# All score banks seeded with the mask by the scalar engine, the stacks' upper half copied by GpSimd, and a new order of attention's steps

## The edit

1. `SC[1]` and `SC[2]` are seeded like `SC[0]`: after the exp of a bank ScalarE writes `[0, mask]` for each of its two heads into it (`seed`, 128x256 bf16), and the QK matmul adds to that. TensorE keeps the mask matmul for the very first unit only. There are thus 24 `mask` steps in a sequence where there were 8.
2. The copy of `RA` into the high half of `STK` goes from ScalarE to GpSimd (8 a sequence; the prologue keeps it on ScalarE).
3. `flip` waits for the exp alone, with one semaphore for each bank.
4. The step lists of the four engines are rewritten, and so is where the steps of the next phase stand beside the last sequence.

```diff
-        s_chain, s_tick, s_sptick = sem("s_chain"), sem("s_tick"), sem("s_sptick")
+        s_chain, s_tick, s_sptick, s_pooltick = (sem(f"s_{x}") for x in ("chain", "tick", "sptick", "pooltick"))
...
-        ou_full, ou_free, pr_full = sem("ou_full"), sem("ou_free"), sem("pr_full")
+        ou_full, ou_free = sem("ou_full"), sem("ou_free")
+        pr_full = [sem(f"pr_full{i}") for i in range(3)]
...
         SCALAR_STEPS = steps("""
-            flip.0 at.0 stack.0.0.0 stack.0.0.1 score.3 score.4 mask.1 score.5 turn.0.0.0.0 at.1 flip.3
...
+            at.0 turn.0.0.0.0 flip.0 score.3 mask.3 turn.0.0.0.1 score.4 score.5 mask.4 turn.0.0.1.0 at.1 mask.5
+            flip.3 score.6 score.7 turn.0.0.1.1 mask.6 mask.7 score.8 mask.8 vals.0 turn.0.1.0.0 pv.0 flip.6
...
         GPSIMD_STEPS = steps("""
-            rope.0.1 stats rope.1.0 rope.1.1 next-rope.0.0
+            stack.0.0.0 stack.0.0.1 rope.0.1 stack.0.1.0 stack.0.1.1 stats rope.1.0 stack.1.0.0 stack.1.0.1
+            rope.1.1 stack.1.1.0 stack.1.1.1 next-rope.0.0
         """)
...
+                elif kind == "stack":
+                    f, w, t = a
+                    wait_alone(pool, s_rr, b * 4 + (2 * f + w + 3), s_pooltick)
+                    pf, pw, pb = (1 - f, 1, b - 1 + f) if w == 0 else (f, 0, b)
+                    use = ("turn", pf, pw, t, 1)
+                    wait_alone(pool, fr_full[fr(use)], pb * 12 + ((14 + USES[use]) // 2 + 1), s_pooltick)
+                    dst = STK[:, t, :, 0:2, :] if w == 0 else STK[:, t, :, 0:4:2, :]
+                    nc.gpsimd.tensor_copy(dst, RA[:, t, :, :].unsqueeze(2).to_broadcast([P, HH, 2, HD])).then_inc(s_hi, 1)
...
-                    ins.then_inc(pr_full if j == 0 else sc_free[j], 1)
+                    ins.then_inc(pr_full[j], 1)
                 elif kind == "mask":
-                    u, = a
-                    act.wait_ge(pr_full, b * 8 + (u + 1))
-                    nc.scalar.copy(SC[0][:, :].rearrange("p (h n) -> p h n", h=4),
-                                   maskb[:, :].unsqueeze(1).to_broadcast([P, 4, P])).then_inc(sc_free[0], 1)
+                    n, = a
...
+                    u, j = n // 3, n % 3
+                    act.wait_ge(pr_full[j], b * 8 + (u + 1))
+                    if j == 0:
+                        nc.scalar.copy(SC[0][:, :].rearrange("p (h n) -> p h n", h=4),
+                                       seed[:, P:2 * P].unsqueeze(1).to_broadcast([P, 4, P])).then_inc(sc_free[0], 1)
+                    else:
+                        nc.scalar.copy(SC[j][:, :].rearrange("p (h n) -> p h n", h=2),
+                                       seed[:, :].unsqueeze(1).to_broadcast([P, 2, 2 * P])).then_inc(sc_free[j], 1)
...
                         pr = 2 * (u % 4) + j - 1
-                        nc.tensor.matmul(bank[:, :].rearrange("p (h n) -> p h n", h=2),
-                                         QT[:, hf, pr, P:S], KTT[:, hf, pr, :, :], start=True, stop=False)
-                        ins = nc.tensor.matmul(
-                            bank[:, :].rearrange("p (h n) -> p h n", h=2)[:, :, P:S], identb[:, :],
-                            maskb[:, :].unsqueeze(1).to_broadcast([P, 2, P]), start=False, stop=True)
+                        ins = nc.tensor.matmul(bank[:, :].rearrange("p (h n) -> p h n", h=2),
+                                         QT[:, hf, pr, P:S], KTT[:, hf, pr, :, :], start=opens, stop=not opens,
+                                         skip_group_check=not opens)
+                        if opens:
+                            ins = nc.tensor.matmul(
+                                bank[:, :].rearrange("p (h n) -> p h n", h=2)[:, :, P:S], identb[:, :],
+                                seed[:, P:2 * P].unsqueeze(1).to_broadcast([P, 2, P]), start=False, stop=True)
...
-                    if j == 0:
-                        pe.wait_ge(pr_full, b * 8 + (u + 1))
-                    else:
-                        pe.wait_ge(sc_free[j], b * 8 + (u + 2))
+                    pe.wait_ge(pr_full[j], b * 8 + (u + 1))
...
+    SCALAR_BESIDE = {
+        "pv.0": "norm.0", "mask.9": "norm.1", "mask.13": "high.0", "score.18": "high.1",
+        "score.22": "norm.2", "score.23": "high.2", "pv.7": "norm.3",
+        "end.at.0": "codes.0 high.3 norm.4 norm.5", "end.at.1": "high.4 codes.1 codes.2 high.5",
+    }
```

More of the change, by code:

```diff
@@ L124, in attention_phase @@
         rope = sb("rope", [P, 4, TPB, HD])
-        maskb = sb("maskb", [P, P], BF16)
+        seed = sb("seed", [P, 2 * P], BF16)
         identb = sb("identb", [P, P], BF16)
@@ L161, in attention_phase @@
         TENSOR_STEPS = steps("""
[L162 to L171, removed]
+            flip.0 proj.0.1.0 score.3 flip.1 at.0 score.4 turn.0.0.0.0 proj.0.1.1 flip.2 score.5 o.0.0 turn.0.0.0.1
@@ new lines, in attention_phase @@
+            o.0.1 flip.3 turn.0.0.1.0 score.6 at.1 flip.4 turn.0.0.1.1 proj.0.2.0 score.7 flip.5 score.8 o.1.0
+            o.1.1 proj.0.2.1 turn.0.1.0.0 pv.0 flip.6 turn.0.1.0.1 out.0 score.9 turn.0.1.1.0 flip.7 pv.1 flip.8
+            turn.0.1.1.1 score.10 out.1 score.11 flip.9 xt.0 score.12 xt.1 flip.10 pv.2 score.13 proj.1.0.0 flip.11
+            score.14 out.2 proj.1.0.1 flip.12 flip.13 score.15 pv.3 score.16 flip.14 proj.1.1.0 score.17 flip.15
+            out.3 flip.16 score.18 score.19 proj.1.1.1 turn.1.0.0.0 flip.17 score.20 pv.4 turn.1.0.0.1 turn.1.0.1.0
@@ L172, in attention_phase @@
+            flip.18 out.4 turn.1.0.1.1 score.21 proj.1.2.0 pv.5 flip.19 turn.1.1.0.0 score.22 proj.1.2.1 flip.20
+            out.5 score.23 turn.1.1.0.1 turn.1.1.1.0 flip.21 flip.22 pv.6 turn.1.1.1.1 next-proj.0.0.0 out.6
+            next-score.0 flip.23 next-proj.0.0.1 pv.7 next-score.1 next-score.2 out.7
         """)
         VECTOR_STEPS = steps("""
-            flip.1 score.3 flip.2 stack.0.0.0 at.0 score.4 score.5 o.0.1 stack.0.0.1 rope.0.1 score.6 at.1
-            score.7 score.8 stats flip.4 flip.5 norm o.1.1 stack.0.1.0 stack.0.1.1 score.9 out.0 turn.0.1.0.0
@@ L176, in attention_phase @@
[L176 to L180, removed]
@@ L181, in attention_phase @@
-            out.7
+            stack.0.0.0 score.3 at.0 stack.0.0.1 rope.0.1 score.4 flip.1 flip.2 score.5 o.0.1 stats at.1 score.6
+            score.7 flip.4 norm score.8 stack.0.1.0 o.1.1 flip.5 stack.0.1.1 turn.0.1.0.0 out.0 score.9
+            turn.0.1.0.1 flip.7 turn.0.1.1.0 score.10 turn.0.1.1.1 flip.8 out.1 score.11 xt.0 score.12 flip.10 xt.1
+            score.13 flip.11 score.14 out.2 rope.1.0 score.15 score.16 flip.13 flip.14 score.17 out.3 stack.1.0.0
+            score.18 stack.1.0.1 rope.1.1 flip.16 score.19 flip.17 score.20 out.4 stack.1.1.0 score.21 flip.19
@@ L182, in attention_phase @@
+            score.22 stack.1.1.1 turn.1.1.0.0 flip.20 score.23 out.5 turn.1.1.0.1 turn.1.1.1.0 flip.22 turn.1.1.1.1
+            out.6 next-score.0 flip.23 next-rope.0.0 next-score.1 out.7 next-score.2
         """)
         SCALAR_STEPS = steps("""
-            flip.0 at.0 stack.0.0.0 stack.0.0.1 score.3 score.4 mask.1 score.5 turn.0.0.0.0 at.1 flip.3
-            turn.0.0.0.1 turn.0.0.1.0 score.6 score.7 mask.2 score.8 stack.0.1.0 turn.0.0.1.1 stack.0.1.1 vals.0
-            pv.0 flip.6 turn.0.1.0.0 turn.0.1.0.1 score.9 pv.1 mask.3 turn.0.1.1.0 turn.0.1.1.1 flip.9 pv.2
@@ new lines, in attention_phase @@
+            flip.3 score.6 score.7 turn.0.0.1.1 mask.6 mask.7 score.8 mask.8 vals.0 turn.0.1.0.0 pv.0 flip.6
+            turn.0.1.0.1 turn.0.1.1.0 score.9 pv.1 turn.0.1.1.1 mask.9 score.10 xt.0 flip.9 mask.10 score.11 xt.1
+            pv.2 mask.11 score.12 score.13 mask.12 score.14 flip.12 mask.13 mask.14 score.15 score.16 pv.3 mask.15
+            mask.16 score.17 flip.15 mask.17 score.18 turn.1.0.0.0 mask.18 pv.4 turn.1.0.0.1 turn.1.0.1.0 score.19
+            score.20 flip.18 turn.1.0.1.1 mask.19 score.21 pv.5 turn.1.1.0.0 mask.20 vals.1 score.22 turn.1.1.0.1
@@ L192, in attention_phase @@
+            turn.1.1.1.0 mask.21 flip.21 pv.6 turn.1.1.1.1 score.23 mask.22 mask.23 next-score.0 next-mask.0 pv.7
+            next-score.1 next-score.2 next-mask.1 next-mask.2
         """)
         GPSIMD_STEPS = steps("""
-            rope.0.1 stats rope.1.0 rope.1.1 next-rope.0.0
+            stack.0.0.0 stack.0.0.1 rope.0.1 stack.0.1.0 stack.0.1.1 stats rope.1.0 stack.1.0.0 stack.1.0.1
+            rope.1.1 stack.1.1.0 stack.1.1.1 next-rope.0.0
         """)
@@ L206, in attention_phase @@
         """)
+        GPSIMD_PROLOGUE = steps("""
+            stats rope.1.0 rope.1.1 next-rope.0.0
+        """)
         SCALAR_PROLOGUE = steps("""
@@ L209, in attention_phase @@
             stack.1.1.1 turn.1.0.0.0 turn.1.0.0.1 turn.1.0.1.0 turn.1.0.1.1 vals.1 turn.1.1.0.0 turn.1.1.0.1
-            turn.1.1.1.0 turn.1.1.1.1 next-score.0 next-score.1 next-mask.0 next-score.2
+            turn.1.1.1.0 turn.1.1.1.1 next-score.0 next-mask.0 next-score.1 next-score.2 next-mask.1 next-mask.2
         """)
@@ L302, in gpsimd @@
```

(77 more changed lines are left out.)

## The program it belongs to

```python
x = L0_attn_x                                   # 8 sequences of 256 tokens, 512 features
x = x + _L0_attn_ref(_layernorm(x), wq, wk, wv, wo)      # 32 heads of 16, rotary, causal
x = x + _L0_ffn_ref(_layernorm(x), ...)                  # silu(x Wg) * (x Wu), then Wd; int4 weights
x = x + _L1_attn_ref(_layernorm(x), ...)                 # token mixing by powers of a gate, plus an ffn
x = x + _L1_ffn_ref(_layernorm(x), ...)                  # 8 experts of rank 16, the top 2

# inside _L0_attn_ref
scores = jnp.einsum('bqhd,bkhd->bhqk', q, k) * scale
scores = jnp.where(causal[None, None], scores, jnp.finfo(scores.dtype).min)
probs = jax.nn.softmax(scores, axis=-1)
out = jnp.einsum('bhqk,bkhd->bqhd', probs, v).reshape(b, s, d)
return out @ wo
```

## The kernel as it stood

| what | value |
|---|---|
| median of three runs | 1389.02 us (1386.71 to 1389.09) |
| profiled execution, its own time | 1386.13 us |
| its span in the profile | 1384.3 us |
| busy share of the span: PE, DVE, ACT, POOL | 95%, 65%, 56%, 26% |
| granted TensorE clock, mean | 0.992 |
| chain that ended last, shares of the span | PE 76%, DVE 13%, ACT 5%, issue 3%, POOL 1%, DMA 1% |
| attention lies at | about 0 to 520 us |

### Its profile

How to read it: one execution, slowest core, us unless ns; L and a number is a source line. 1 busy time by engine, 2 the same in 40 slices (tenths; PEclk the granted TensorE clock), 3 DMA queues, 4 the chain that set the end, 5 groups by cost and what they waited for, 6 DMA issues and landing times.

```text
span 1384.3 us, 22301 instructions
## 1 busy us (share of the span) xinstructions
PE 1322.0 (95%) x8113; PEld 1096.2 (79%) x8113; DVE 894.3 (65%) x1645; ACT 773.9 (56%) x1579; POOL 356.5 (26%) x263
## 2 busy tenths in 40 slices
PE   6899999999999978999999999999999999999996
PEld 5788888888888756788788787777888888888885
DVE  5988888888888877756866877767522232223445
ACT  4888787877878786656656766632211221223332
POOL 3111000101000105666666776501110120110000
PEclk8999999999999999999999999999999999999998
DMA  4100000000000113001201300100010010000001
GB/s 158 62 32 1 1 0 0 0 0 0 0 0 0 35 45 106 16 1 35 88 1 44 117 16 1 31 31 24 23 46 1 11 58 0 23 1 0 31 32 61
DMA packets 15495, 39.24 MB, mean 28 GB/s; under 512 B 2240, under 2 KB 2624, under 8 KB 14912
## 3 DMA queue, kind: packets, MB, share of 16 engines
q1 hardware_dynamic: 15424, 38.30, 8.4%
HBM read 34.10 MB, written 4.19 MB: 28 GB/s over the span
## 4 chain that ended last, share of the span: by engine, by line
PE 76%; DVE 13%; ACT 5%; issue 3%; POOL 1%; DMA 1%; SPq 0%; DVEq 0%; ACTq 0%; POOLq 0%
PE PB L63 16%; PE PB L65 16%; PE PB L64 16%; PE PB L1523 6%; PE PB L1525 6%; PE PB L621 4%; PE PB L578 2%; DVE anmx L481 2%; DVE taPT L487 2%; PE PB L638 2%; DVE taKTT L473 2%; ACT taPR L385 1%; PE PB L606 1%; DVE tT L1164 1%; DVE X L1181 1%
## 5 line engine op out<-in xcount | busy, mean ns | idle before, releaser
L1164 DVE SCALAR_TENSOR_TENSOR tT<-PB,tsgu,tT 128x512 f32<-128x512 f32 x224 | 157.8, 745 | 100.7 <-PE PB L1525 93.1
L887 POOL TENSOR_TENSOR tT<-tT 128x512 f32<-128x512 f32 x112 | 171.6, 1532 | 143.9 <-DVE tT L1164 143.9
L976 ACT ACTIVATE tT<-PB,tsgu 128x512 f32<-128x512 f32 x224 | 141.9, 685 | 113.7 <-PE PB L1525 108.3
L385 ACT ACTIVATE taPR<-PB,anmx 128x128 f32<-128x128 f32 (+1 forms) x512 | 177.0, 431 | 38.2 <-DVE anmx L481 35.8
L1523 PE MATMUL PB<-tXTH,tQ 128*128 128x512 f32 x448 | 177.2, 395 | 9.4 <-DVE tT L1164 7.1
L1525 PE MATMUL PB<-tXTL,tQ 128*128 128x512 f32 x448 | 174.7, 390 | 0.0
L1359 DVE TENSOR_TENSOR tHF<-PB,tSG 128x512 f32<-128x512 f32 x40 | 27.7, 692 | 180.8 <-PE PB L65 180.8
L316 POOL TENSOR_TENSOR taRA<-taRA,taRB 128x512 f32<-128x512 f32 x31 | 39.8, 1284 | 386.3 <-DVE taRB L456 386.3
L481 DVE TENSOR_REDUCE anmx<-PB 128x2 f32<-128x512 f32 (+1 forms) x192 | 127.1, 684 | 13.0 <-PE PB L600 6.2
L63 PE MATMUL PB<-tXTH,tGUH 128*128 128x512 f32 x320 | 125.2, 391 | 0.0
L65 PE MATMUL PB<-tXTH,tGUL 128*128 128x512 f32 x320 | 124.6, 389 | 0.0
(11 more groups left out here) (179 smaller groups left out, 3183.1 us busy)
## 6 DMA issues: line engine op xcount, KB each, us to landing
tRGI<-in_gu SPq DMA_DIRECT2D x14, 512.0 KB, 4.3
tRG<-in_gu SPq DMA_DIRECT2D x10, 512.0 KB, 3.6
X<-in_x SPq DMA_DIRECT2D x8, 512.0 KB, 3.5
X<-in_wqkvo SPq DMA_DIRECT2D x4, 1024.0 KB, 7.4
out<-X SPq DMA_DIRECT2D x8, 512.0 KB, 2.8
tRDI<-in_d SPq DMA_DIRECT2D x14, 256.0 KB, 2.8
tSC<-in_sd SPq DMA_DIRECT2D x14, 256.0 KB, 4.1
tRD<-in_d SPq DMA_DIRECT2D x10, 256.0 KB, 3.3
```

The source lines that it names most:

```text
L385: ins = nc.scalar.activation(PR[:, j, h * w:(h + 1) * w], SC[j][:, h * w:(h + 1) * w], ACT.Exp, bias=nmx[:, j, h:h + 1])
L887: nc.gpsimd.tensor_tensor(t[:, 0, :], t[:, 0, :], t[:, 1, :], ALU.add).then_inc(self.s_sum, 1)
L976: nc.scalar.activation(self.T[:, m % 4, p, :], PB[k][:, :], ACT.Identity, scale=self.sgu[:, c:c + 1]).then_inc(self.s_ta, 1)
L1164: nc.vector.scalar_tensor_tensor(t, PB[k][:, :], self.sgu[:, c:c + 1], t, ALU.mult, ALU.add).then_inc(self.s_tv, 1)
```

## Expected

The prediction took TensorE to bound the seven middle sequences of attention. 1389 - 15 (mask matmuls) + 1 (last sequence) = 1375, plus 1 for new waits: 1376 us, 1365 to 1390 in 8 of 10 cases.

## Timing with the edit

New time over old: 0.9854, so faster.

| | before | after |
|---|---|---|
| median | 1388.05 us (1386.71 to 1389.09, 4 runs) | 1367.84 us (1367.27 to 1368.13, 4 runs) |
| ratio | | 0.9854 (95%: 0.9837 to 0.9871) |
| span of the profiled execution (its own time) | 1384.3 us (1386.13) | 1366.2 us (1367.98) |
| busy: PE, DVE, ACT, POOL | 1322.0, 894.3, 773.9, 356.5 us | 1308.7, 900.0, 806.6, 392.1 us |
| chain that ended last | PE 76%, DVE 13%, ACT 5% | PE 82%, DVE 9%, ACT 3% |

The account below looks back on a forecast made before the run.

Parts of the forecast that it names:

- TensorE bounds the seven middle sequences: Attention's seven middle sequences: TensorE sets the pace, busy 97.62 of 100 us, against VectorE's 83.02 and ScalarE's 78.24.
- The 59 us read for a sequence: Middle sequences of attention before the change: about 59 us each, read from 23 GpSimd additions, four a sequence, in 340 us.
- the period fell to 57 us as forecast: Middle sequences of attention: the time of one sequence was to fall from about 59 us to 57 us.
- the bad case: Attention: ScalarE and its waits set a 60 us sequence, kernel about 1396 us; slower by over 0.2% had chance 0.15.
- 16 x 0.12 = 1.9 us a sequence, and 15 us over eight: TensorE in attention: 16 mask matmuls removed a sequence, 0.12 us each, saving 1.9 us a sequence, 15 us over eight.
- I give 1 us back for new waits: Whole kernel: new waits were to cost 1 us, raising the sum from 1375 to 1376 us.
- ScalarE at 89% stays below TensorE: Middle sequences: seeds less copies add 4.6 us to ScalarE, 46 to 51 us of 57, 89% busy, still below TensorE.
- GpSimd has room for the copies: Attention: GpSimd takes 8 copies, estimated 10 us a sequence from its 1.284 us addition; it was idle 297.6 of 340 us.
- The strongest way to the other side: Attention: ScalarE answers late, TensorE waits for bank releases, 60 us a sequence, about 1396 us; slower by over 0.2%: 0.15.
- The last sequence: End of attention, where ScalarE is busier than TensorE: seeds cost some 2 to 3 us unless moved steps compensate; counted plus 1.

## Looking back

### Why the prediction held, and where its sum was wrong

Forecast were 1376 us, 1365 to 1390, and faster with 0.76. Measured were 1367.84 us, 20.2 us less than before: inside the range, in the direction that was forecast, and 8 us below the likeliest case. The sum was 15 us for TensorE's matmuls, with 1 us lost in the last sequence and 1 us to new waits. That it came out as near as it did is in part luck: the matmuls were priced too high by about 6 us, and the new order, worth 8 us, was priced as a loss of 1.

**The main cause** of the win has two parts of about equal size. The new order took away TensorE's waits: alone it takes the kernel from 1386.75 to 1378.62 us. Seeding all banks by ScalarE took 16 matmuls a sequence off TensorE: put back with zeros, they lengthen the kernel's span by 9.6 us, from 1366.2 to 1375.8 (9.3 us by the medians). The two add up to 17.7 of the 20.2 us; the kernel before itself had medians of 1385.96, 1386.75 and 1388.05 us in its three sets of runs, so the rest is hardly more than that scatter. In a sequence of the loop (60.02 us before) the order alone gives 1.33 us, the copies on top of it 0.23 and the seeds 1.27, which makes the 57.19 us of the kernel after.

**That TensorE bounds the seven middle sequences** was right. In the kernel before it was busy 97.4% from 150 to 450 us, in the new order with the mask matmuls 99.4%. The 59 us read for a sequence were 1 us too low: from `out.7` to `out.7` it is 60.02 us. That the period fell to 57 us as forecast is luck, as the reading was 1 us too low and the saving, 2.8 us, 0.9 us larger than the 1.9 forecast. The 60 us named for the bad case was the period that the kernel before already had.

**The step "16 x 0.12 = 1.9 us a sequence, and 15 us over eight"** failed by its size. The 0.12 us is the distance from the start of one mask matmul to the next start, read at one place. The same trace has two distances:

```profile
256.28 0.28 PE L608 MATMUL PB<-amaskb,aidentb 128*128 128x256 bf16 x1
256.40 0.60 PE L621 MATMUL PB<-ident,taPR 128*128 128x128 f32 x4
...
258.63 0.28 PE L608 MATMUL PB<-amaskb,aidentb 128*128 128x256 bf16 x1
258.67 0.54 PE L578 MATMUL PB<-aident_r,taSTK 128*128 128x128 f32 x4
```

Of the 92 mask matmuls from 120 to 460 us, 41 have 0.12 us to the next start and 51 have 0.04; the mean is 0.075 us, which makes 1.2 us a sequence and 9.6 us over eight. The Trainium skill ("TensorE: Matmul & The Clock Gate", Back-to-back issue gap) gives N / 2.4 + 2.5 ns between isolated matmuls at the full clock, by which I estimate 109 ns for 256 columns. The rows at 0.12 us agree with that, those at 0.04 us do not.

Measured in the new order, by the matmul put back with zeros, were 0.078 us each: 1.25 us a sequence, 9.6 us in all. By TensorE's busy time in a sequence the removal was worth more, 1.73 us (58.09 to 56.36), of which 0.48 came back as idle time (0.35 to 0.83). A matmul is listed with 0.28 us and so reaches over the next start, which makes the busy time a rough measure; how the small price divides between the short distance and the idle time is not shown. In the old order, with the matmuls left out and nothing in their place, only 0.75 us a sequence was won (6.8 us in all), while idling grew from 1.59 to 2.18 us. In the first sequence the removal was worth 1.1 us (it ended at 94.80 us with the zero matmuls and at 93.66 without), but the rest of the change took that back, as the kernel before ended it at 93.74 us (single profiles).

**The step "I give 1 us back for new waits"** failed too, and has the wrong sign. The order was taken for a risk alone. But 2.6% of TensorE's time in those sequences was idle, 1.59 us in each, and a new order can win that. With all mask matmuls kept and the copies on ScalarE, the new lists left 0.36 us and took the kernel from 1386.75 to 1378.62 us. This was in the trace of before: TensorE's transposes of `out` waited for ScalarE's copy of `pv`, and `SC[0]`'s matmul for its seed. The longest, about 0.7 us in each sequence, is at its end: the old list has `pv.7 out.7`, so TensorE had nothing to do while ScalarE copied; the new one has `pv.7 next-score.1 next-score.2 out.7`, two QK products between them, and the wait is gone.

**That ScalarE at 89% stays below TensorE** was right: it was busy 89.1% from 150 to 450 us. Two kernels in the new order with 16 matmuls a sequence on TensorE, one with the seeds on ScalarE (88% busy) and one without (75%), took 1377.14 and 1377.36 us. **That GpSimd has room for the copies** was right as well, and their size was not: 0.613 us each against an estimate of 1.284 from the addition. The addition reads two tensors and the copy one. The Trainium skill ("GPSIMD Engine Reference", Engine selection) has GpSimd about twice as slow as VectorE with two inputs and at roughly line rate with one. The trace agrees: with two inputs of 128x512 GpSimd took 1.283 us and VectorE 0.729, and with one GpSimd took 0.613 us and VectorE, copying from PSUM, 0.682. Alone the move to GpSimd is worth nothing (ratio 1.0002).

**The strongest way to the other side**, that ScalarE answers late and TensorE waits for banks, is real, but not through ScalarE's load. With the changed banks and copies but the old lists the kernel takes 1413.41 us, 2% more than before. ScalarE is busy 81% there, against 79% before; what is late is the seed in its queue, for which the QK matmul waits (14.7 us from 120 to 460 us). A second cost comes with it: in four of the loop's six sequences the granted clock of TensorE was 0.95 to 0.97 instead of 1.00, and these took 64.17 us in the mean where the two others took 62.3. In each of the four the clock fell to the lower of its two levels (1.2 and 2.4 GHz) 0.6 to 1.5 us after TensorE had ended a wait of 2.2 us for the seed; in the two others a wait of the same length had no fall behind it. The price forecast for this case, 1396 us, was too low.

**The last sequence** was counted with plus 1 us; it became 2.5 us shorter (58.41 to 55.89), partly by moving work behind it: three pairs of the next phase's transposes stood before its end where there had been four. In both kernels a matmul of the next phase then waits 1.25 us for VectorE; it starts at 543.33 us in the kernel before and at 526.10 after. The lead was 17.2 us there, of the 19.6 at the end of attention. The new order with its places beside the last sequence is most of it: with the mask matmuls kept and the copies on ScalarE the last sequence already took 55.99 us. The seeds cost about 0.8 us there, where 2 to 3 us were forecast (56.41 against 55.57 us, the matmuls on TensorE in both), and the removed matmuls gave 0.5 (56.41 to 55.89); these are single profiles. Which of the moved steps gave back how much was not tried.

### What to carry to other kernels

When a bounding engine is 97% busy and every engine follows a written list, the missing 3% can be worth as much as the work that you can take off it: here 8.1 us for the order and 9.6 us for the matmuls. Price a removed instruction by the mean distance to the next start over all its rows, not by one row (0.075 against 0.12 us here), expect a part of it to come back as waiting, and look for the idle time first. A resource that gains a step before it is free again (a bank that must be seeded) needs the lists written anew: seeds and copies in one placement within the old order cost 27 us, in part by a lower granted clock, where in the new order they won about 11 (1378.62 to 1367.84 us).

### What the runs showed of the hardware

The time between the first and the second phase of the feed-forward parts moves from run to run by a DMA's landing. ScalarE waits there for a 256 KB load of `in_fuse`, and TensorE behind it; below, ScalarE's and PE's rows of the kernel before, then of the kernel after.

```profile
901.61 0.72 ACT L992 ACTIVATE tFH<-tRD,tcdis 128x512 fp32r<-128x512 f32 x1 [2.32 <-DMA tRD<-in_fuse]
...
908.48 0.47 PE L63 MATMUL PB<-tFH,tHH 128*128 128x512 f32 x1 [2.05 <-DVE X L1181]
```

```profile
883.73 0.72 ACT L1030 ACTIVATE tFH<-tRD,tcdis 128x512 fp32r<-128x512 f32 x1 [0.67 <-DMA tRD<-in_fuse]
...
890.60 0.47 PE L63 MATMUL PB<-tFH,tHH 128*128 128x512 f32 x1 [0.32 <-DVE X L1211]
```

TensorE's wait was 0.81 us in the new order with the zero matmuls, 0.84 with the mask matmuls and no seeds, 0.31 with seeds and copies in the old order, 0.41 in the kernel before without its mask matmuls, 1.93 with the copies alone moved and 1.96 with the new order alone. So 1.7 of the 18.1 us between the two profiled spans may not be the change's; the medians stand 20.2 us apart, and the ratio's interval means 17.9 to 22.6 us.
